# A state-space layer and a routed expert layer in one kernel: the router's weights made stationary, the routing stretch written out, products moved by half a step, experts spread over two more steps

## The chip, the cores and the metric

One core of a Trainium2 chip. It has five engines with queues of their own: TensorE (PE; its weight loads are listed as PEld), VectorE (DVE), ScalarE (ACT), GpSimd (POOL) and SyncE (SP), which here only issues DMAs. Each queue is worked off strictly in the order in which the program writes it, and engines wait for each other by semaphores. The metric is the device time of one execution in microseconds, the median of several runs; lower is better.

## The reference

The input is x, 4 sequences of 1024 tokens of 256 numbers, all float32. Two layers read the same normalised input, and both results are added to x:

```
xn  = layernorm(x)
out = x + mamba(xn) + moe(xn)

mamba: x_in, z = split(xn @ in_proj)                      # 512 channels each
       x_in  = silu(causal_conv4(x_in) + conv_b)
       delta = softplus(x_in @ x_proj_dt @ dt_proj + b)   # 512 channels
       B, C  = x_in @ x_proj_bc                           # 16 states each
       h[t]  = exp(delta * A) * h[t-1] + delta * B * x_in # per channel and state
       y     = sum_s h * C + D * x_in
       out   = (y * silu(z)) @ out_proj
moe:   logits = xn @ Wr + br                              # 32 experts
       the 8 largest sigmoid(logits) of a token, normalised, are its weights
       out = shared(xn) + sum over its 8 experts of weight * down(silu(gate) * up)
```

An expert has 256 -> 128 (gate and up) and 128 -> 256 (down). 4096 tokens with 8 experts each are 32768 rows of expert work.

## The kernel before, in words

The 4096 tokens are cut in 8 chunks of 512 (`CHUNKS`, `T`), a chunk in four blocks of 128 tokens (`TT`). The program has two parts.

The **routing stretch** comes first. For each chunk j the engines do: `norm_stats` and `norm` (VectorE; the inverse root by GpSimd's `make_rstd`), which fill the rows in `raw_rows[j % 4]`; `turn_x` (TensorE, eight transposes) and `copy_xT` (ScalarE); `router` (TensorE, L1192), which for each block of 128 tokens multiplies two halves of the turned tokens, as the stationary operand, with the router's weights, and adds the bias by a product of a row of ones with `router_b`; `take_logits`, `choose` (eight largest) and `weigh` (VectorE; the exponential is ScalarE's `router_exp`). `keep_rows` (SyncE) then writes the finished rows to DRAM (`row_store`). Beside it stand `fuse` / `keep_fused` (four products that fold the two dt projections into one matrix, `dt_fused`, through the banks `p_xd` and `p_side`), `constants` (VectorE's scaling of small weights, after all setup loads), and the whole preparation of chunk 0: the turned input (`turn_xn`), its projections (`in_proj`), the convolution (`convolve`, `tanh_conv`, `gate_x`), the B and C products (`b_and_c`, `turn_bc`), dt (`dt_proj`), softplus (`softplus_exp`, `softplus_back`, `softplus_rest`, `softplus_ln`, `softplus_sum`) and delta times x (`delta_x`, `turn_du`). The order is made by a loop over `ROUNDS` = 11 rounds that each engine runs for itself: round r does the statistics of chunk r, the transposes of chunk r - 1, the choice of chunk r - 2, the weights of chunk r - 3, and the dictionary `MEANWHILE` says which of chunk 0's side steps follow. Behind the rounds VectorE runs `route` (L946), which from the counts of all chunks works out each row's slot (`count_pairs` and `find_experts` on TensorE help), and then the last side steps (`AFTER_ROUTING`).

The **scan** comes second: 128 steps, 16 states for each of 8 chunks (`ALL_STEPS`; step n is chunk n // 16, state n % 16). In a step ScalarE makes four decays (`make_decay`) and four inputs (`make_uT`), TensorE turns the inputs into PSUM (`turn_u(n, 0..3)`), VectorE scans four blocks of channels (`scan(n, 0..3)`), TensorE turns the states back (`turn_h`), and VectorE adds them into y (`add_y`). Side work of the neighbouring chunks is done in between: `SIDE` and a `table` on each engine give, for a state s and a place 1 to 6 in the step, what is done there (kinds "post", "own" and "pre": for the chunk before, this one and the next). `beside(table, c, s, place)` issues it. `turn` numbers all fillings of the bank `p_side` in that order, so that filler (`filled`) and reader (`got`) agree.

In steps 0 to 35 GpSimd writes each row to its eight slots in DRAM by indirect DMAs, eight in a step (`spread_some`; 32 spare rows first, then 256 writes). From step `FIRST_MOE` = 38 on the experts run: 288 tiles of 128 slots, worked off in 144 pairs. A pair q is loaded by SyncE (`load_pair`), turned (`turn_tokens`, `take_xg`), multiplied (`gate_up`, then `gate` on ScalarE and `gated_up` on VectorE, then `down`), scaled (`take_down`), and added to the result by GpSimd's indirect DMAs (`add_pair`), which wait for the adds before them. `pairs_in(n)` deals the pairs to the steps up to `LAST_MOE`, in shares by state (`SHARE`, all 8); a step has one or two, `first` and `second` (on ScalarE `early` and, one step on, `late`).

The semaphores around the change: `c_act` counts ScalarE's exponential of A (`a_exp`), `fused` and `fused_kept` the folded matrices, `routed` the routers, `xs2` GpSimd's gated inputs, which `b_and_c` waits for.

## Time and profile before

| what | us |
|---|---|
| median of 3 runs | 1936.9 (1932.9 to 1939.19) |
| the profiled execution, its own time | 1935.57 |
| its span, first to last instruction | 1933.5 |
| busy: TensorE / VectorE / ScalarE / GpSimd | 1634.1 / 1328.2 / 1168.9 / 911.7 |
| mean granted TensorE clock | 0.918 |

The profile is of one execution. Times are in microseconds from its first instruction unless marked ns. A group of instructions is a line of the kernel with engine, operation, output and inputs, number of instructions, busy time, mean of one in ns, and behind the second bar the idle time of the engine just before them with what ended it. A float32 product of the program is two instructions on TensorE, so a pair's 18 products count double.

### The profile page before, as it was taken

The numbers are of one execution on the slowest core, as the hardware profiler recorded it, in microseconds if no ns is written. First come the engines' busy times: TensorE is split into PE (matmuls) and PEld (weight loads), VectorE is DVE, ScalarE is ACT, GpSimd is POOL, SyncE is SP. The second block draws the span as 40 slices with busy tenths as digits, with TensorE's granted clock in tenths as the row PEclk, the third lists the DMA queues.
The fourth block names the chain that finished last, engine by engine and source line by source line (L and its number), as shares of the span: only waits on it lengthen the run. The fifth ranks groups of instructions, "written<-read, shape, count | busy, mean of one in ns | idle before, by whom it ended". The sixth has DMA issues, their size and how long they took to land.

```text
span 1933.5 us, 30446 instructions
## 1 busy us (share of the span) xinstructions
PE 1634.1 (85%) x9804; PEld 1269.7 (66%) x9804; DVE 1328.2 (69%) x1894; ACT 1168.9 (60%) x2106; POOL 911.7 (47%) x790
## 2 busy tenths in 40 slices
PE   7873767585859898998989999799997998989975
PEld 4531544464546677877778777787777876778764
DVE  4644886678767856768567686667866677666793
ACT  1222775557556756667666676656776576665671
POOL 1123687877784434334444454444554344543420
PEclk9666988798979998999989999899998999999997
DMA  4337333343325666777767776687766776766770
GB/s 163 114 106 253 102 114 124 111 128 118 127 96 138 137 137 137 175 150 161 166 137 177 160 167 151 135 187 165 165 155 136 166 169 146 173 148 150 176 138 11
DMA packets 249547, 278.76 MB, mean 144 GB/s; under 512 B 99069, under 2 KB 201950, under 8 KB 248414
## 3 DMA queue, kind: packets, MB, share of 16 engines
q1 hardware_dynamic: 189214, 187.89, 35.8%
q0 software_dynamic: 60176, 88.94, 23.0%
q8 instruction: 79, 1.29, 0.3%
q14 instruction: 78, 0.64, 0.1%
HBM read 178.19 MB, written 107.05 MB: 148 GB/s over the span
## 4 chain that ended last, share of the span: by engine, by line
PE 32%; DMA 6%; issue 6%; DVE 5%; ACT 2%; POOL 2%; SPq 0%; POOLq 0%; DVEq 0%; ACTq 0%
PE p_gu L1417 7%; DMA out_y<-y_rows,token_of 5%; PE p_h L1380 4%; PE p_u L1390 4%; PE p_xd L1429 4%; DVE h L1113 3%; PE p_side L1275 2%; PE p_xd L1399 2%; PE p_side L1266 2%; PE p_gu L1409 2%; DVE y L1123 1%; PE p_side L1334 1%; DMA row_ring<-slot_store 1%; PE p_side L1242 1%; PE p_side L1314 1%
## 5 line engine op out<-in xcount | busy, mean ns | idle before, releaser
L543 POOL DMA_INDIRECT out_y<-y_rows,token_of x144 | 226.6, 1574 | 586.8 <-ACT y_rows L785 517.4
L1113 DVE TENSOR_TENSOR_SCAN h<-decay_sb,h_kept,p_u 128x512 f32<-128x512 f32 x256 | 321.5, 1271 | 142.8 <-PE p_u L1390 98.7
L1113 DVE TENSOR_TENSOR_SCAN h<-decay_sb,p_u 128x512 f32<-128x512 f32 x256 | 306.4, 1211 | 159.8 <-PE p_u L1390 103.3
L766 ACT ACTIVATE decay_sb<-delta,a_neg 128x512 f32<-128x512 f32 x512 | 364.8, 717 | 84.1 <-DVE h L1113 84.0
L1390 PE MATMUL p_u<-ident,u_area 128*128 128x128 f32 x2048 | 328.5, 286 | 103.0 <-DVE h L1113 75.9
L1390 PEld LDWEIGHTS p_u<-ident,u_area 128*128 128x128 f32 x2048 | 253.1, 147 | 193.5 <-DVE h L1113 71.7
L757 ACT ACTIVATE u_area<-du,bcT 128x512 f32<-128x512 f32 x512 | 356.9, 713 | 0.3
L1123 DVE SCALAR_TENSOR_TENSOR y<-p_h,bcT,y 128x512 f32<-128x512 f32 x512 | 354.6, 733 | 2.6 <-PE p_h L1380 2.1
L1380 PE MATMUL p_h<-ident,h 128*128 128x128 f32 x2048 | 311.8, 287 | 25.7 <-DVE y L1123 24.2
L1417 PE MATMUL p_gu<-area 128*128 128x128 f32 x2304 | 304.0, 282 | 0.0
L515 POOL DMA_INDIRECT slot_store<-row_ring,slot_of x256 | 258.4, 1009 | 75.2 <-issue 75.0
L1417 PEld LDWEIGHTS p_gu<-area 128*128 128x128 f32 x2304 | 274.5, 192 | 26.9 <-issue 9.2
L1380 PEld LDWEIGHTS p_h<-ident,h 128*128 128x128 f32 x2048 | 249.6, 148 | 42.4 <-DVE y L1123 33.9
L543 POOL DMA_INDIRECT odd_sum<-y_rows,token_of x144 | 223.3, 1551 | 59.4 <-issue 45.1
L785 ACT ACTIVATE y_rows<-p_xd,w_col 128x256 f32<-128x256 f32 x288 | 120.2, 469 | 125.8 <-PE p_xd L1429 122.7
L1429 PE MATMUL p_xd<-area 128*128 128x256 f32 x576 | 150.9, 385 | 4.6 <-ACT area L777 4.6
L1275 PE MATMUL p_side<-xnT,in_w 128*128 128x512 f32 x256 | 125.9, 615 | 5.6 <-DVE z_gate L1041 2.9
L1334 PE MATMUL p_side<-xs,dt_fused 128*128 128x512 f32 x256 | 123.5, 608 | 6.1 <-ACT delta L707 5.9
L777 ACT ACTIVATE area<-p_xd 128x512 f32<-128x512 f32 x144 | 85.8, 596 | 65.2 <-PE p_xd L1399 60.4
L1429 PEld LDWEIGHTS p_xd<-area 128*128 128x128 f32 x576 | 102.0, 193 | 29.1 <-issue 20.3
L1128 DVE SCALAR_TENSOR_TENSOR area<-area,p_gu 128x256 f32<-128x256 f32 x144 | 59.4, 413 | 75.9 <-ACT area L772 73.6
L1399 PE MATMUL p_xd<-ident,row_ring 128*128 128x128 f32 x576 | 88.2, 276 | 18.0 <-ACT y_rows L785 14.5
(172 smaller groups left out, 1824.7 us busy)
## 6 DMA issues: line engine op xcount, KB each, us to landing
area<-in_expert_w SPq DMA_DIRECT2D x288, 384.0 KB, 4.2
row_ring<-slot_store SPq DMA_DIRECT2D x144, 256.0 KB, 4.7
x_row<-row_store SPq DMA_DIRECT2D x8, 580.0 KB, 6.6
slot_store<-spare_row SPq DMA_DIRECT2D x1, 4640.0 KB, 18.2
row_ring<-row_store SPq DMA_DIRECT2D x8, 580.0 KB, 4.9
w_col<-slot_store SPq DMA_DIRECT2D x288, 0.5 KB
odd_sum<-spare_row SPq DMA_DIRECT2D x1, 4224.0 KB, 28.1
area<-in_x SPq DMA_DIRECT2D x8, 512.0 KB, 5.5
```

Of the source, the lines that this page charges most:

```text
L515: pool.indirect_dma_start(slot_store[:, :], bass.IndirectOffsetOnAxis(ap=slot_of[:, at:at + 1], axis=0), rows[j % 2][:, t, :], None).then_ ...
L543: pool.indirect_dma_start((io["out"], odd_sum)[j][:, :], bass.IndirectOffsetOnAxis(ap=token_of[:, k, j:j + 1].bitcast(U32), axis=0), y_row ...
L757: act.activation(u_area[:, m % U_SLOTS, :], du[:, t, :], ACT.Copy, scale=bcT[c % 2][:, t, s:s + 1])\
L766: act.activation(decay_sb[:, g % 2, :], delta[c % 2][:, g, :], ACT.Exp, scale=a_neg[:, s * G + g:s * G + g + 1])\
L1113: dve.tensor_tensor_scan(h[n % 2][:, g, :], decay_sb[:, g % 2, :], p_u[g % 2][:, :], initial, ALU.mult, ALU.add).then_inc(S["scan"], 1)
L1123: dve.scalar_tensor_tensor(out=tile, in0=p_h[t % 2][:, :], scalar=bcT[c % 2][:, t, NS + s:NS + s + 1], in1=tile, op0=ALU.mult, op1=ALU.add ...
L1275: mm = pe.matmul(p_side[:, :], in_w[:, k, m * P:(m + 1) * P], xnT[:, k, :], start=(k == 0), stop=(k == KM - 1))
L1334: mm = pe.matmul(p_side[:, :], dt_fused[:, g, m * P:(m + 1) * P], xs2[:, g, :], start=(g == 0), stop=(g == G - 1))
L1380: mm = pe.transpose(p_h[t % 2][:, g * P:(g + 1) * P], h[n % 2][:, g, t * P:(t + 1) * P], ident[:, :])
L1390: mm = pe.transpose(p_u[g % 2][:, t * P:(t + 1) * P], u_area[:, slot, g * P:(g + 1) * P], ident[:, :])
L1417: mm = pe.matmul(p_gu[q % 2][:, i * 2 * NI + j * P:i * 2 * NI + (j + 1) * P], w[:, at:at + NI], xgT[q % 2][:, k, j * P:(j + 1) * P], start ...
L1429: mm = pe.matmul(p_xd[:, j * DM:(j + 1) * DM], hid[q % 2][:, j * P:(j + 1) * P], w_tile[(2 * q + j) % W_RING][:, GU_COLS:W_COLS], start=Tr ...
```

## The change

Six edits.

1. Router: the weights (128 x 32) are the stationary operand and the 512 tokens the moving one, so that a chunk takes two products; ScalarE copies the 32 x 512 result and adds the bias (`take_lT`, new), and TensorE turns it back (`turn_logits`, new). The product with a row of ones is gone.
2. The routing stretch has no rounds any more. Each engine's queue is written out as a list of calls. Among other things `negate_a` is taken out of `constants`, which no longer waits for ScalarE; all four `fuse` use the bank `p_xd`; `route` stands before the last two `softplus_back`, the last `weigh` and `softplus_sum`; loads of chunks 4 to 7 stand behind `keep_rows` and `load_x_row`.
3. In the scan, `b_and_c` moves from (10, 1) and (10, 2) to (10, 2) and (10, 3), `turn_bc`, the first two dt products and their copies by as much; `dt_proj` 2 and 3 stay. `tanh_conv(2)` moves from (8, 3) to (9, 1).
4. On TensorE place 2 stands before `turn_u(n, 3)` instead of behind `turn_h(n - 1, 3)`.
5. On ScalarE `gate(late)` stands before `take_xg(late + 1)`; the first pair's `turn_tokens(0)` and `take_xg(0)` come a little later in their step.
6. `LAST_MOE` is 123 for 121, and two states have a share of 7 for 8. The pairs of chunks 2 to 7 are 17, 27, 27, 27, 27, 19 where they were 17, 28, 27, 28, 28, 16.

```
-SHARE = (8, 8, 8, 8, 8, 8, 8, 8, 8, 8, 8, 8, 8, 8, 8, 8)
+SHARE = (8, 7, 8, 8, 8, 8, 8, 8, 8, 8, 7, 8, 8, 8, 8, 8)
...
-LAST_MOE = 121
+LAST_MOE = 123
...
-            for r in range(ROUNDS):
-                if r >= 3:
-                    keep_rows(r - 3)
-                if 4 <= r + 3 < CHUNKS:
-                    load_x(r + 3)
-                if r == 3:
-                    load_x_row(0)
-                if r == 6:
-                    sp.wait_ge(S["c_pool"], 5)
-                    tail = slot_store[SURE * P:SLOTS, :].rearrange("(k p) r -> p k r", p=P)
-                    sp.dma_start(tail, spare_row[:, :].rearrange("p (o r) -> p o r", o=1)
-                                 .broadcast_to([P, TILES - SURE, ROW])).then_inc(S["spare_tiles"], 16)
+            keep_rows(0)
+            load_x(4)
+            load_x(5)
+            load_x_row(0)
+            load_x(6)
+            keep_rows(1)
+            keep_rows(2)
+            load_x(7)
+            keep_rows(3)
+            keep_rows(4)
+            keep_rows(5)
+            spare_tail()
+            keep_rows(6)
+            keep_rows(7)
...
+            make_rstd(0)
+            make_rstd(1)
+            make_rstd(2)
...
+            gate_x(3)(0)
+            softplus_rest(0)(0)
+            softplus_rest(1)(0)
+            number_rows(6)
+            number_rows(7)
+            softplus_rest(2)(0)
+            softplus_rest(3)(0)
...
+            def take_lT(j):
+                if j == 0:
+                    act.wait_ge(S["consts"], 16 * len(const_loads))
+                act.wait_ge(S["routed"], j + 1)
+                wait(act, S["lT_turned"], j - 1)
+                act.activation(lT[j % 2], p_gu[j % 2][0:NE, :], ACT.Identity, bias=router_b[:, :])\
+                   .then_inc(S["lT"], 1)
...
-                (8, 2): [("pre", take_x(3)), ("pre", tanh_conv(1))], (8, 3): [("pre", tanh_conv(2))],
-                (9, 2): [("pre", tanh_conv(3))], (10, 2): [("pre", take_bc)], (10, 3): [("pre", take_bcT)],
-                (11, 2): [("pre", take_dt(0))], (11, 3): [("pre", softplus_exp(0))], (12, 1): [("pre", take_dt(1))],
+                (8, 2): [("pre", take_x(3)), ("pre", tanh_conv(1))], (9, 1): [("pre", tanh_conv(2))],
+                (9, 2): [("pre", tanh_conv(3))], (10, 3): [("pre", take_bc)], (11, 1): [("pre", take_bcT)],
+                (11, 3): [("pre", take_dt(0))], (12, 1): [("pre", softplus_exp(0)), ("pre", take_dt(1))],
...
+            copy_xT(0)
+            take_lT(0)
+            copy_xT(1)
+            copy_xT(2)
+            router_exp(0)
+            take_lT(1)
+            copy_xT(3)
+            a_exp()
+            router_exp(1)
+            take_lT(2)
+            take_xnT(0)(0)
+            router_exp(2)
+            take_lT(3)
+            take_xnT(1)(0)
...
+            take_lT(7)
+            tanh_conv(3)(0)
+            take_bc(0)
+            take_bcT(0)
+            router_exp(6)
+            take_dt(0)(0)
+            softplus_exp(0)(0)
+            take_dt(1)(0)
+            softplus_exp(1)(0)
+            take_dt(2)(0)
+            softplus_exp(2)(0)
+            router_exp(7)
+            take_dt(3)(0)
+            softplus_exp(3)(0)
+            softplus_ln(0)
...
+                if late is not None:
+                    gate(late)
                 if late is not None and late + 1 < PAIRS:
                     take_xg(late + 1)
-                if late is not None:
-                    gate(late)
...
-                dve.wait_ge(S["c_act"], 1)
...
+            def negate_a():
+                dve.wait_ge(S["c_act"], 1)
+                dve.tensor_scalar(a_neg[:, :], a_neg[:, :], -1.0, None, ALU.mult).then_inc(S["c_dve"], 1)
...
+            norm_stats(0)
+            norm_stats(1)
+            norm(0)
+            norm_stats(2)
+            norm(1)
+            norm_stats(3)
+            constants()
+            norm(2)
+            take_logits(0)
+            choose(0)
+            weigh(0)
+            norm(3)
+            negate_a()
+            keep_fused(0)
+            norm_stats(4)
+            take_logits(1)
+            norm_stats(5)
+            norm(4)
+            choose(1)
+            keep_fused(1)
+            take_logits(2)
+            weigh(1)
+            choose(2)
+            norm_stats(6)
+            weigh(2)
+            take_logits(3)
+            convolve(0)(0)
+            choose(3)
+            norm(5)
+            keep_fused(2)
+            convolve(1)(0)
+            weigh(3)
+            take_logits(4)
+            norm(6)
+            choose(4)
+            weigh(4)
+            norm_stats(7)
+            convolve(2)(0)
+            take_logits(5)
+            norm(7)
+            choose(5)
+            keep_fused(3)
+            convolve(3)(0)
+            take_logits(6)
+            choose(6)
+            weigh(5)
+            take_logits(7)
+            weigh(6)
+            softplus_back(0)(0)
+            choose(7)
+            softplus_back(1)(0)
             route()
-            alone(table, -1, *AFTER_ROUTING)
+            softplus_back(2)(0)
+            softplus_back(3)(0)
+            weigh(7)
+            softplus_sum(0)
+            delta_x(0)(0)
+            delta_x(1)(0)
...
+                for i in range(KM):
+                    mm = pe.matmul(p_gu[k][0:NE, :], router_w[:, i, :], xT32[k][:, i, :],
+                                   start=(i == 0), stop=(i == KM - 1))
+                mm.then_inc(S["routed"], 1)
+
+            def turn_logits(j):
+                pe.wait_ge(S["lT"], j + 1)
                 for t in range(TT):
-                    out = p_gu[k][:, t * NE:(t + 1) * NE]
-                    for i in range(KM):
-                        pe.matmul(out, xT32[k][:, i, t * P:(t + 1) * P], router_w[:, i, :], start=(i == 0), stop=False)
-                    mm = pe.matmul(out, ones_row[:, :], router_b[:, :], start=False, stop=True)
-                mm.then_inc(S["routed"], 1)
+                    mm = pe.transpose(p_gu[j % 2][:, t * NE:(t + 1) * NE], lT[j % 2][:, t * P:(t + 1) * P],
+                                      ident[0:NE, 0:NE])
+                mm.then_inc(S["lT_turned"], 1)
...
-                (10, 1): [("pre", b_and_c(0))], (10, 2): [("pre", b_and_c(1))], (10, 3): [("pre", turn_bc)],
-                (11, 1): [("pre", dt_proj(0, 0))], (11, 2): [("pre", dt_proj(0, 1))],
-                (11, 3): [("pre", dt_proj(1, 0))], (12, 1): [("pre", dt_proj(1, 1))],
-                (12, 2): [("pre", dt_proj(2, 0))], (12, 3): [("pre", dt_proj(2, 1))],
-                (13, 1): [("pre", dt_proj(3, 0))], (13, 2): [("pre", dt_proj(3, 1))],
-                (15, 3): [("pre", turn_du(0))], (15, 4): [("pre", turn_du(1))], (15, 5): [("pre", turn_du(2))],
-                (15, 6): [("pre", turn_du(3))],
+                (10, 2): [("pre", b_and_c(0))], (10, 3): [("pre", b_and_c(1))], (11, 1): [("pre", turn_bc)],
+                (11, 2): [("pre", dt_proj(0, 0))], (11, 3): [("pre", dt_proj(0, 1))],
+                (12, 1): [("pre", dt_proj(1, 0)), ("pre", dt_proj(1, 1))], (12, 2): [("pre", dt_proj(2, 0))],
+                (12, 3): [("pre", dt_proj(2, 1))], (13, 1): [("pre", dt_proj(3, 0))],
+                (13, 2): [("pre", dt_proj(3, 1))], (15, 3): [("pre", turn_du(0))], (15, 4): [("pre", turn_du(1))],
...
+            turn_x(0)
+            router(0)
+            turn_x(1)
+            turn_x(2)
+            turn_logits(0)
+            router(1)
+            turn_logits(1)
+            router(2)
+            turn_x(3)
+            fuse(0)
+            fuse(1)
+            router(3)
+            turn_logits(2)
+            turn_xn(0)(0)
+            turn_x(4)
+            turn_xn(1)(0)
+            turn_w(0)
+            in_proj("x0", 0, 0)(0)
+            in_proj("x0", 0, 1)(0)
+            turn_logits(3)
+            fuse(2)
+            in_proj("x1", 1, 0)(0)
+            in_proj("x1", 1, 1)(0)
+            router(4)
+            turn_x(5)
+            in_proj("x2", 2, 0)(0)
+            in_proj("x2", 2, 1)(0)
+            turn_logits(4)
+            router(5)
+            fuse(3)
+            turn_x(6)
+            turn_logits(5)
+            router(6)
+            in_proj("x3", 3, 0)(0)
+            in_proj("x3", 3, 1)(0)
+            turn_x(7)
+            turn_logits(6)
+            router(7)
+            turn_logits(7)
+            b_and_c(0)(0)
+            b_and_c(1)(0)
+            turn_bc(0)
+            dt_proj(0, 0)(0)
+            dt_proj(0, 1)(0)
+            dt_proj(1, 0)(0)
+            dt_proj(1, 1)(0)
             count_pairs()
+            dt_proj(2, 0)(0)
+            dt_proj(2, 1)(0)
+            dt_proj(3, 0)(0)
+            dt_proj(3, 1)(0)
             find_experts()
-            alone(table, -1, *AFTER_ROUTING)
+            turn_du(0)(0)
...
+                beside(table, c, s, 2)
                 turn_u(n, 3)
                 if n >= 1:
                     turn_h(n - 1, 3)
-                beside(table, c, s, 2)
```

## Rows read from the trace of the kernel before

**Rows 1.** Stretches: length; busy PE, PEld, DVE, ACT, POOL; clock; DMA share; GB/s.

```profile
0.00:24.00 24.00, 12.69 (x38) 9.26 (x39) 7.88 (x32) 2.37 (x3) 5.22 (x20) 1.00 0.92 324
24.00:156.30 132.30, 102.74 (x332) 62.35 (x330) 66.73 (x267) 33.48 (x66) 23.29 (x29) 0.73 0.34 110
...
193.00:604.30 411.30, 296.68 (x1622) 212.77 (x1621) 311.36 (x348) 256.77 (x419) 319.25 (x327) 0.87 0.34 115
...
620.60:1852.80 1232.20, 1150.13 (x7471) 935.74 (x7469) 856.81 (x1106) 829.16 (x1547) 545.75 (x398) 0.97 0.71 156
1852.80:1896.00 43.20, 28.91 (x183) 21.89 (x181) 42.92 (x48) 28.37 (x44) 4.22 (x3) 0.92 0.56 107
```

**Rows 2.** Waits of VectorE, 24 to 193: total us, times, longest.

```profile
DVE scratch L1064 <- ACT scratch L669: 18.1, 2, 14.8
DVE shared_hgb L854 <- ACT a_neg L601: 16.8, 1, 16.8
```

**Rows 3.** Timeline of VectorE, 150 to 194: start, us, instruction.

```profile
151.32 0.43 DVE L1074 TENSOR_SCALAR sp_back<-scratch 128x512 f32<-128x512 f32 x1 [4.63 <-ACT scratch L714]
156.41 2.29 DVE L1081 TENSOR_TENSOR delta<-delta,scratch 128x2048 f32<-128x2048 f32 x1 [4.65 <-ACT scratch L720]
158.86 0.91 DVE L951 MEMSET area<- 128x1024 f32 x1 [0.16 <-issue]
...
179.49 2.34 DVE L1089 TENSOR_TENSOR scratch<-delta,xs 128x1024 f32<-128x1024 f32 x2
193.04 1.22 DVE L1113 TENSOR_TENSOR_SCAN h<-decay_sb,p_u 128x512 f32<-128x512 f32 x1 [11.21 <-ACT decay_sb L766]
```

**Rows 4.** Groups by line, 0 to 193: busy us, mean ns, idle before.

```profile
L1202 PE MATMUL p_gu<-router_w,h 128*128 128x32 f32 x128 | 28.8, 359 | 10.1 <-ACT h L592 10.1
...
L1203 PE MATMUL p_gu<-router_b,ones_row 1*128 1x32 f32 x64 | 17.7, 363 | 0.0
...
L1314 PE MATMUL p_side<-xs,bc_w 128*32 128x512 f32 x8 | 6.3, 959 | 0.0
...
L690 ACT ACTIVATE x_pad<-p_side 32x512 f32<-32x512 f32 x1 | 0.6, 586 | 12.4 <-PE p_side L1314 12.4
```

**Rows 5.** Groups of TensorE by line, 620 to 1853.

```profile
L1417 PE MATMUL p_gu<-area 128*128 128x128 f32 x2304 | 304.0, 282 | 0.0
...
L1429 PE MATMUL p_xd<-area 128*128 128x256 f32 x576 | 150.9, 385 | 4.6 <-ACT area L777 4.6
L1399 PE MATMUL p_xd<-ident,row_ring 128*128 128x128 f32 x573 | 87.9, 276 | 18.0 <-ACT y_rows L785 14.5 <-DMA row_ring<-slot_store 3.3
...
L1409 PE MATMUL p_gu<-expert_of,expert_b 64*128 64x256 f32 x288 | 70.9, 326 | 0.0
```

**Rows 6.** Timeline of TensorE, `fuse` in two banks.

```profile
35.07 6.67 PE L1211 MATMUL p_xd<-y 128*128 128x512 f32 x8 [0.41 <-DVE dt_fused L879]
41.57 3.60 PE L1211 MATMUL p_side<-y 128*128 128x512 f32 x8
```

**Rows 7.** Timeline of all engines, a VectorE product beside GpSimd and alone.

```profile
86.95 1.27 POOL L475 TENSOR_TENSOR xs<-xs,scratch 128x512 f32<-128x512 f32 x1 [0.95 <-ACT xs L683]
86.96 1.40 DVE L932 TENSOR_TENSOR aff_top<-aff,delta 128x128 f32<-128x128 f32 x1
...
107.07 0.29 DVE L932 TENSOR_TENSOR aff_top<-aff,delta 128x128 f32<-128x128 f32 x1
```

**Rows 8.** Groups of GpSimd by line, 193 to 604.

```profile
L515 POOL DMA_INDIRECT slot_store<-row_ring,slot_of x256 | 258.4, 1009 | 75.2 <-issue 75.0 <-ACT delta L707 0.2
```

**Rows 9.** Waits of TensorE, 620 to 1853.

```profile
PE p_u L1390 <- DVE h L1113: 20.1, 26, 5.2
...
PE p_xd L1399 <- ACT y_rows L785: 14.5, 4, 4.3
PE p_side L1314 <- POOL xs L475: 14.1, 5, 5.0
...
PE p_xd L1429 <- ACT area L777: 4.6, 4, 1.2
```

138 lines of the change are left out of this document (65 added, 73 removed), and 2 rows, old and new, of the table SIDE.

## The prediction

> **What bounds the kernel now.** I read the busy times by stretch first [rows 1]. Four stretches have four different limits. From 24 to 156 us, while tokens are routed, no engine is full: VectorE works 66.7 of 132.3 us, and TensorE's 102.7 are spent at a mean granted clock of 0.73, a mix of its two levels (1.2 and 2.4 GHz). From 193 to 604 us, steps 0 to 35, GpSimd works 319 of 411 us, not counting the gaps between its issues. From 621 to 1853 us, steps 38 to 121, TensorE works 1150.1 of 1232.2 us, 93.3%. From 1853 to 1896 us, the last six steps, VectorE is full (42.9 of 43.2) and TensorE works 28.9.
>
> Then the waits in the first stretch. VectorE stands still 16.8 us once, in front of the first constant, because `constants` waits for ScalarE's exponential of A, and that sits behind the second chunk's copy; and 18.1 us (14.8 in one piece) in front of a convolution [rows 2]. Both are matters of queue order. VectorE's own timeline gives the end of the stretch [rows 3]: the fourth `softplus_back` 151.32, `softplus_sum` 156.41, `route` from 158.86 to `delta_x` at 179.49, which takes 2.34, first scan 193.04. So 11.2 us lie between `delta_x` and the scan, and routing costs 193 us in all.
>
> **The routing stretch: the sum.** Router first. The 128 + 64 matmuls of L1202 and L1203 keep TensorE 28.8 + 17.7 = 46.5 us, 5.8 a chunk [rows 4]. The new router is two products with a 128x32 stationary operand and 512 columns; the nearest row is `b_and_c` (L1314), four such products in 6.3 us, so 3.1 a chunk. To that come a 32x512 copy with bias (L690: 0.59) and four small transposes, at most 4 x 0.28 by L1399's mean [rows 5]. TensorE so saves 5.8 - 3.1 - 1.1 = 1.6 us a chunk, 13 over eight. Little of it is on VectorE's path by itself; what counts is the order.
>
> I walk the new order of VectorE with these durations. The weights come when the first burst of DMA is over: 22 us (an estimate: the DMA engines are full, 0.92, up to 24 [rows 1], and the 1 MB of x4 and x5, the end of that burst, now waits behind `keep_rows(0)`). From there VectorE has the same 66.7 us of work before `softplus_sum`, less its waits of today, and new waits:
> (a) at `keep_fused(0)`. VectorE gets there 10.3 us after the weights, at about 33 (constants, a norm, logits, choose, weigh, a norm). TensorE must first do `turn_logits(0)`, two routers, `turn_logits(1)`, `turn_x(3)` and `fuse(0)` one after another, with one copy between: about 0.8 + 3.1 + 0.6 + 0.7 + 3.1 + 1.9 + 6.7 = 17 us from 27 on, at the lower clock, where eight instructions of `fuse` took 6.67; at the upper clock the next eight took 3.60 [rows 6]. It ends at 44: wait 11.
> The others are estimates, walked in the same way with the durations of the same instructions in the trace:
> (b) at `convolve(1)`, behind `fuse(2)` and two products of x: 3.
> (c) at `take_logits(7)`, since `router_exp(6)` stands on ScalarE behind `take_bcT`: 4.
> (d) at `softplus_back(0)` and `(1)`, each behind one dt product, copy and exponential: 2.5 + 3.
> (e) small ones, the count among them: 2.5.
> Sum 26. Then `route` 20.6. It now stands ahead of the last two `softplus_back`, `weigh(7)` and `softplus_sum`, which today are done before it. From the last back to the sum are 5.1 us today [rows 3]; now 8.8, as GpSimd has two backs' products to do in a row, with `weigh(7)` inside: 5.3 us of waiting for the logarithm. Then sum 2.3, `delta_x` 2.3, and 11.2 to the scan. GpSimd's products beside denser VectorE work: +3, below. First scan: 22 + 66.7 + 26 + 3 + 20.6 + 5.3 + 2.3 + 2.3 + 11.2 = 159.4, against 193.0: **-33.6**. Bounds: with TensorE at the upper clock (a) falls to 6 and the other waits from 15 to 10, and without collisions, the first scan is at 146; with it at the lower one in the bc, dt and count products as well (four products of eight instructions, each 3.1 longer by rows 6) +12, first scan 172.
>
> One price is from contention. A VectorE product of two SBUF operands (L932) took 1.40 us beside a GpSimd product of 1.27, 0.29 at another time [rows 7]: 1.1 lost. There are twelve such GpSimd products in the stretch, and eight of them now run beside work of VectorE that doesn't wait. I take three more collisions than today, +3; bounds 0 and +9. The Trainium skill ("SBUF — State Buffer", "Who interferes with whom") states that a VectorE instruction with two SBUF inputs and a GpSimd instruction that reads SBUF exclude each other for the whole instruction; by that rule each of the eight costs up to its 1.27, and the first scan would come at about 167, which speaks against packing them.
>
> Queues that the DMAs are moved past: x4 and x5 are asked for at about 32, behind `keep_rows(0)`, 13 us ahead of `norm_stats(4)` at 45; x6 waits for the landing of those rows, x7 for `weigh(2)`, both some 15 us ahead of their use. The tail of spare rows and the three large fills stay behind `keep_rows`; GpSimd asks for them only after 32 spare writes. I cost all at nothing; should a load take longer than its 13 to 15 us, VectorE waits for the rest.
>
> **Steps 0 to 35: 0.** GpSimd's 256 indirect writes of 1.01 us have 0.3 us of issue each between them, 75.2 in all [rows 8]; with its 319.3 busy us [rows 1] that is 394.5 of 411.3, 96%. The stretch begins with the first scan and moves with it. What the new places win on TensorE here is waiting for GpSimd again. Bounds -3 and +6.
>
> **Steps 38 to 122.** TensorE is the limit, so only its waits and its share of work count.
> `b_and_c` half a step later: TensorE waits 14.1 us (5 times, 5.0 at most) for GpSimd's last `gate_x` [rows 9]. The new place stands behind a pair's products and the transposes, more than 5 us later, so it goes in full; part should come back as a wait for the logarithm, whose GpSimd products stand behind the same adds. I take **-9**, bounds 0 and -14.
> Experts two steps longer: the pairs of a chunk fall from 28 to 27 in three chunks, and the last chunk takes 19 for 16. A pair costs TensorE (304.0 + 70.9 + 150.9 + 87.9) / 144 = 4.3 us [rows 5]. Two steps of 7.2 us, with 4.8 of TensorE work each (28.9 / 6), join the full stretch: 14.4 out of the end, 9.6 / 0.933 = 10.3 into it: **-4**, bounds 0 and -8.
> Side work ahead of the fourth scan input: the fourth scan comes up to 1.9 us later where nothing else holds it, the copies behind the side work 0.9 us earlier. TensorE's waits for scans are 20.1 us in all, 26 times [rows 9]; gain at most that, loss at most 1 us in some 25 steps. 0. `gate` ahead of `take_xg`, dt products bunched at (12, 1): TensorE waits 4.6 us for that chain [rows 9]; gain at most 4.6; if `softplus_back(0)` now stalls VectorE, 1 to 2 us in five chunks. 0. The 3 to 4 us before `turn_tokens` at a chunk's last step (14.5 in all, [rows 9]) stay: they come from ScalarE's logarithm, which isn't moved.
>
> **Sum.** -33.6 - 9 - 4 = -46.6. The profiled execution took 1935.6 us (span 1933.5); the median of the runs shown is 1936.9, 1.3 above. 1935.6 - 46.6 = 1889, and against the median **1890 us**.
>
> **Rivals.**
> Slow routing: TensorE stays at its lower clock and the collisions cost 9: first scan 172 to 178, 1902 to 1908 us. For it: the clock of 0.73 and more idling than today. Against: fewer TensorE instructions.
> The full stretch gives nothing: waits removed come back in the chain of adds, softplus and logarithm at the end of a chunk: 1890 + 13 = 1903. For it: GpSimd's adds are in order with those products. Against: 93.3% busy.
> All waits go: half of the 20.1 goes too, and the walk's short end holds: 1890 - 10 - 13 = 1867, so 1862 to 1876.
> Slower: the late bc and dt products push the logarithm past step 14, so that each chunk's du products, and the next chunk's first scan, come half a step (7.5 us) late at seven borders: +52, more than the 46.6 won: about 1942. It decides if the delay at (11, 3) is still there at (14, 2). Against: dt2 and dt3 keep their places.
>
> **Chances.** Forecast (1876 to 1901) 0.59; slow routing 0.15; no gain in the full stretch 0.09; all waits go 0.10; slower 0.04; the rest, near no change, 0.03. The range 1864 to 1912 leaves out the slow rival and the ends. About 0.3% (5.8 us) is what a measurement tells from no change: faster 0.93, within 0.02, slower 0.05.
>
> **What would show it.** First scan at 148 to 168; VectorE's 16.8 and 14.8 us waits gone, one of about 11 before `keep_fused(0)`; 411 us from first scan to the last indirect write; no wait of `b_and_c` for xs; six idle steps at the end become four of 7.2. It is wrong if the first scan comes after 178, if the stretch of GpSimd changes its length by over 6 us, or if a chunk with 27 pairs takes longer than 238 us.

## The result: 1859.8 us, below the predicted range

The changed kernel takes 1859.8 us (median of 4, 1858.1 to 1860.8) against 1934.9 us for the kernel before in the same comparison: a ratio of 0.960, 95% interval 0.958 to 0.962. Its profiled execution took 1860.8 us with a span of 1859.0; the span before was 1933.5. So the profiled span fell by 74.5 us where the sum had 46.6. The direction was right and the size was not: the time lies 4 us under the low end of the range. By stretches, the first scan comes 41.9 us earlier (33.6 forecast), steps 0 to 37 take 3.1 us longer (0) and steps 38 to 123 take 35.5 us less (13).

Busy time by stretch of the changed kernel: length; busy TensorE, its weight loads, VectorE, ScalarE, GpSimd; granted clock; share of the DMA engines; GB/s. The last three lines answer [rows 1].

```profile
24.00:100.00 76.00, 61.23 (x188) 25.00 (x188) 58.58 (x229) 26.77 (x58) 11.65 (x16) 0.86 0.36 115
...
151.10:565.60 414.50, 304.99 (x1615) 216.53 (x1614) 310.96 (x348) 258.33 (x420) 319.09 (x327) 0.86 0.38 128
581.70:1793.20 1211.50, 1152.94 (x7536) 941.67 (x7534) 864.46 (x1123) 842.83 (x1564) 548.04 (x398) 0.98 0.72 159
1793.20:1821.20 28.00, 17.04 (x118) 12.29 (x116) 28.00 (x32) 17.80 (x28) 4.23 (x3) 1.00 0.84 161
```

The same 76 us of routing in the kernel before, for the first line:

```profile
24.00:100.00 76.00, 61.82 (x216) 40.58 (x214) 43.42 (x176) 17.24 (x40) 7.23 (x13) 0.70 0.28 87
```

VectorE does 58.6 us of work in those 76 where it did 43.4. The stretch of GpSimd's writes kept its length (411.3, now 414.5, of which 3.8 is one slow issue of an output DMA). Steps 38 to 123 took 1247.0 us from first scan to first scan and now take 1211.4. TensorE's busy time in them fell from 1160.8 to 1152.9 us and its idle time from 86.2 to 58.6.

VectorE's waits in the routing of the changed kernel, from 20 us on: total, times, longest. They answer [rows 2].

```profile
DVE h L1177 <- ACT decay_sb L787: 11.2, 1, 11.2
DVE logits L970 <- ACT aff_e L618: 6.3, 1, 6.3
DVE sp_back L1138 <- ACT scratch L735: 5.3, 2, 3.1
DVE shared_hgb L915 <- DMA shared_ub<-in_shared_ub: 5.1, 1, 5.1
DVE delta L1145 <- ACT scratch L741: 3.2, 1, 3.2
DVE a_neg L939 <- ACT a_neg L622: 2.9, 1, 2.9
DVE dt_fused L943 <- PE p_xd L1317: 2.0, 1, 2.0
```

The 16.8 and the 14.8 us of [rows 2] are gone, and what came instead is smaller than forecast. VectorE's timeline (start, us, instruction) gives the end of the stretch, to be set beside [rows 3]: `route`, `softplus_sum`, `delta_x`, first scan at 151.1 instead of 193.0.

```profile
106.56 0.91 DVE L1015 MEMSET area<- 128x1024 f32 x1 [0.16 <-issue]
...
135.23 2.29 DVE L1145 TENSOR_TENSOR delta<-delta,scratch 128x2048 f32<-128x2048 f32 x1 [3.17 <-ACT scratch L741]
137.56 2.36 DVE L1153 TENSOR_TENSOR scratch<-delta,xs 128x1024 f32<-128x1024 f32 x2
151.13 2.33 DVE L1177 TENSOR_TENSOR_SCAN h<-decay_sb,p_u 128x512 f32<-128x512 f32 x2 [11.21 <-ACT decay_sb L787]
```

TensorE's waits in steps 38 to 123 of the changed kernel, which answer [rows 9]: `b_and_c` no longer waits for xs, 14.1 us before. Over the same steps the wait for scans was 21.8 us and is 19.1; the other half of what was won in waits comes in pieces of at most 3.4 us.

```profile
PE p_u L1497 <- DVE h L1177: 19.1, 20, 6.6
PE p_u L1497 <- ACT u_area L778: 16.4, 5, 3.3
PE p_xd L1506 <- ACT y_rows L806: 14.0, 4, 4.2
PE p_side L1451 <- ACT du L748: 4.7, 10, 0.7
PE p_xd L1506 <- DMA row_ring<-slot_store: 1.3, 3, 0.6
PE p_xd L1536 <- ACT area L798: 1.2, 5, 0.2
```

### The profile page after: what moved, and what is told of

Same layout as the page of the kernel before. It is cut to its first block, busy times and chain, and to the rows that moved or that the text cites. A ratio compares the mean times of both kernels' runs of the same rounds, so it can differ in the third digit from the quotient of the medians.

```text
span 1859.0 us, 30204 instructions
## 1 busy us (share of the span) xinstructions
PE 1601.1 (86%) x9676; PEld 1233.0 (66%) x9676; DVE 1322.5 (71%) x1894; ACT 1177.5 (63%) x2114; POOL 913.4 (49%) x789
## 4 chain that ended last, share of the span: by engine, by line
PE 53%; POOL 14%; issue 12%; DVE 9%; DMA 5%; ACT 5%; SPq 1%; POOLq 0%; DVEq 0%; ACTq 0%
PE p_gu L1524 11%; POOL slot_store L512 9%; PE p_u L1497 7%; PE p_h L1485 7%; PE p_xd L1536 5%; DVE h L1177 4%; PE p_side L1381 3%; DMA out_y<-y_rows,token_of 3%; PE p_side L1440 3%; PE p_side L1370 3%; PE p_xd L1506 3%; PE p_gu L1516 2%; DVE y L1187 2%; PE p_side L1346 1%; POOL sp_back L479 1%
## 5 line engine op out<-in xcount | busy, mean ns | idle before, releaser
L1524 PEld LDWEIGHTS p_gu<-area 128*128 128x128 f32 x2304 | 274.9, 192 | 29.1 <-issue 10.1
L793 ACT ACTIVATE area<-p_gu 128x256 f32<-128x256 f32 x144 | 54.6, 379 | 76.2 <-PE p_gu L1524 75.8
```

The source lines that it names most:

```text
L1524: mm = pe.matmul(p_gu[q % 2][:, i * 2 * NI + j * P:i * 2 * NI + (j + 1) * P], w[:, at:at + NI], xgT[q % 2][:, k, j * P:(j + 1) * P], start ...
```

## Experiments on the change itself

Medians are of four runs. Two kernels compared by medians are uncertain by some 5 us, so the span of the profiled execution and the length of steps 38 to 123 in it (from the scans' starts in the trace) stand beside them; where they disagree the text says so.

**Routing alone.** The changed kernel with `b_and_c`'s later place, the side work at place 2, the order of `gate` and the longer run of experts all put back:

```
-SHARE = (8, 7, 8, 8, 8, 8, 8, 8, 8, 8, 7, 8, 8, 8, 8, 8)
+SHARE = (8, 8, 8, 8, 8, 8, 8, 8, 8, 8, 8, 8, 8, 8, 8, 8)
...
-LAST_MOE = 123
+LAST_MOE = 121
...
-                (10, 2): [("pre", b_and_c(0))], (10, 3): [("pre", b_and_c(1))], (11, 1): [("pre", turn_bc)],
...
+                (10, 1): [("pre", b_and_c(0))], (10, 2): [("pre", b_and_c(1))], (10, 3): [("pre", turn_bc)],
...
```

> The changed kernel with edits 3 to 6 undone (b_and_c, place 2, gate, shares), so the kernel before with the router and the written-out routing stretch alone. If the two halves of the gain are independent: first scan at 151 us as in the changed kernel, the stretch of steps 38 to 121 again 1232 us with some 81 us of TensorE waits, and 1893 us in all (1934.9 less 42). Rival: the later start of the large fills or the new order also changes the scan part; then that stretch differs from 1232 by more than 5 us.

Measured 1890.7 us (1888.3 to 1894.6), span 1886.5, first scan 150.2, steps 38 to 123 in 1243.0 us. Both halves stand by themselves, as the theory had it. By spans the routing stretch is worth 47.0 us against 33.6 in the sum: 42.8 at the first scan, 1.7 in steps 0 to 37, 4.0 in steps 38 to 123, less 1.5 behind them. The rest of the change is worth 27.5 by spans and 31.6 by steps 38 to 123, against 13; the changed kernel's slow issue in steps 0 to 37 lies between the two.

**One small edit undone at a time.**

> The changed kernel with edit 3 undone: b_and_c, turn_bc, the first two dt products and tanh_conv(2) at their old places. Theory: the 14 us that TensorE waited for GpSimd's xs come back and nothing takes them up, 1874 to 1876 us. Rival, the prediction's own: a part of the wait only changes its name, as the chain of adds, softplus products and logarithm follows behind; then 1860 to 1869 us.

Measured 1867.5 us (1864.3 to 1872.1), span 1864.3, steps 38 to 123 in 1223.8. The wait for xs is back at 12.5 us in the lines below, and TensorE's wait for scans falls from 19.1 to 11.2 at the same time, so by medians, 7.7 us, and by spans, 5.3, undoing it costs less than its wait: the rival's time held. Steps 38 to 123 alone are 12.4 us longer, though; the span gains back the slow issue and small differences at both ends, so how much of the wait trades places is not settled.

```profile
PE p_side L1420 <- POOL xs L472: 12.5, 5, 4.3
PE p_u L1498 <- DVE h L1177: 11.2, 15, 5.6
```

> The changed kernel with edit 4 undone: place 2 again behind turn_h(n - 1, 3) on TensorE. Theory: this edit holds the part of the gain in the full stretch that the prediction put at nothing, 8 to 12 us: 1868 to 1872 us. Rival, the prediction's: 0 within 3 us, 1857 to 1863.

Measured 1861.8 us (1861.0 to 1863.1), span 1859.8: 2 us by medians, within the rival's 3. Its steps 38 to 123 took 1217.7 us, 6.3 more than in the changed kernel, so the edit may hold up to 6.

> The changed kernel with take_xg ahead of gate again (edit 5). TensorE's waits in front of down fell from 4.6 to 1.2 us with the change; if that is this edit, 1862 to 1864 us. Rival: the waits fell because the pairs sit in other steps; then within 1 us of 1860.

Measured 1861.2 us (1859.6 to 1866.0), span 1858.0, steps 38 to 123 in 1211.1: nothing.

**The longer run of experts undone** (`LAST_MOE = 121`, equal `SHARE`), and then **that edit alone on top of the routing**:

> The changed kernel with the experts ending at step 121 and with equal shares again, all else kept. Undoing the three other small edits one at a time cost 7.7, 2.0 and 1.4 us, 11 of the 30.5 us that lie between routing alone (1890.7) and everything (1860). Theory: the rest sits in the longer run of experts, 1876 to 1882. Rival, the prediction's price for it: 4 us, 1864 to 1866; then the four edits help each other and none of them holds the rest.

> The routing change with the longer run of experts and its shares, and none of the other three small edits. Undone alone that edit cost 11.7 us (1872.0 against 1860.3). Theory: it stands by itself, about as much here, 1890.7 - 11.7 = 1879 (1876 to 1882). Rival: by the prediction's price it gives 4 us, 1886 to 1888, and the other 8 come only together with the later bc and dt products.

Measured 1872.0 us (1870.1 to 1875.5), span 1873.7, without it; 1871.7 us (1866.8 to 1876.0), span 1874.0, with it alone. By spans the two halves of the change in the full stretch add up: 1886.5 with neither, 1873.7 with the bc, place and gate edits, 1874.0 with the experts' edit, 1859.0 with both, so 12.5 to 15.0 us each. By medians each gives 19 us when it comes first and 12 when it comes second; by the length of steps 38 to 123 (1243.0, 1231.2, 1231.1 and 1211.4) it is the other way, 12 first and 20 second. The order in which they come is thus not settled. Either way the experts' edit gives about three times or more of the 4 us predicted. Of the expected figures none was met: the first kernel came between theory and rival, the second 4 us below its theory.

**Two steps more with equal shares.**

```
-SHARE = (8, 7, 8, 8, 8, 8, 8, 8, 8, 8, 7, 8, 8, 8, 8, 8)
+SHARE = (8, 8, 8, 8, 8, 8, 8, 8, 8, 8, 8, 8, 8, 8, 8, 8)
```

> The changed kernel with experts until step 122 but equal shares in every step (28, 27, 27, 27, 27 and 19 pairs in the last six chunks, the 16 to 18 of the chunk before them aside). Theory: the two steps more are what counts, each pair taken out of the full stretch leaving its time there: 1858 to 1863. Rival: the two shares of 7 keep pairs out of the steps with the most side work, and TensorE's waits come back without them: 1865 to 1872.

Measured 1857.6 us (1852.9 to 1859.2), span 1850.6, steps 38 to 123 in 1210.2: the two shares of 7 give nothing.

**Two steps more again, and the same counts placed otherwise.** The first has `LAST_MOE = 125`, equal shares; the second keeps 17, 27, 27, 27, 27 and 19 pairs in the last six chunks as the changed kernel has them and moves only the steps that hold one pair:

```
-SHARE = (8, 7, 8, 8, 8, 8, 8, 8, 8, 8, 7, 8, 8, 8, 8, 8)
+SHARE = (12, 12, 12, 6, 6, 12, 12, 12, 6, 12, 12, 12, 6, 12, 12, 6)
```

> The changed kernel with experts until step 124 and equal shares: three pairs fewer in the four full chunks than its sister kernel with experts until step 122 (1857.6), three more in the last chunk. Theory: each pair moved still takes 6.8 us out of a full chunk and adds 1.8 to the last, as it did from step 120 to 122, where 20.5 us left four chunks and 5.3 came to the last: about 10 us won, 1845 to 1850. Rival: the last chunk's idle time is used up, and a pair moved gives TensorE's 4.3 us on one side and takes them on the other: 1853 to 1858.

> The changed kernel, experts until step 122, the same 27 pairs in each full chunk and 19 in the last, but the five steps of a chunk that hold one pair are now always steps 3, 4, 8, 12 and 15, the longest ones. Theory: how many pairs stand in a chunk sets its time and not which step holds one, 1855 to 1864. Rival: the time depends on the steps, since TensorE's waits differ by 10 us between layouts with equal counts: under 1852 or over 1868.

Measured 1873.0 us (1869.5 to 1875.6) and 1891.1 us (1887.4 to 1892.7): 15 us worse than its sister with more pairs taken out of the full chunks, and 31 us worse than the changed kernel at equal counts. Neither theory nor rival foresaw the first; in the second the rival held. Some of the first's loss is at the end: step 124 now holds experts, and the last four steps take 34.0 us for 28.1. In steps 38 to 123 its TensorE waits 35.4 us for scans where its sister waits 14.3. The theory that the count of pairs sets the time, which stood behind the prediction's price too, falls with both. The profiles show the place at work. Steps 38 to 121 of the second kernel, and then of the changed kernel (columns as above):

```profile
581.00:1803.60 1222.60, 1146.05 (x7390) 931.72 (x7389) 851.75 (x1100) 830.36 (x1534) 535.78 (x390) 0.97 0.70 155
```

```profile
581.75:1772.40 1190.65, 1133.32 (x7390) 924.36 (x7388) 847.07 (x1100) 827.10 (x1534) 535.66 (x390) 0.98 0.72 159
```

Both hold 7390 product records. The first takes 32.0 us longer: 12.7 of it is TensorE's busy time, at a granted clock of 0.97 instead of 0.98, and the other 19 are waits. Its waits from 580 us on, to be read against those of the changed kernel above (du 4.7, rows of tokens 1.3, `y_rows` 14.0):

```profile
PE p_xd L1506 <- ACT y_rows L806: 18.5, 5, 4.1
...
PE p_side L1451 <- ACT du L748: 10.7, 15, 0.8
PE p_xd L1506 <- DMA row_ring<-slot_store: 10.7, 11, 2.2
```

In the first, step 15 always holds one pair, and TensorE waits 2.1 to 2.2 us there between the four turns of du, where it waits 0.9 in a step 15 with two pairs: less expert work stands between them. The token rows come late above all at step 2, the third step in a row with two pairs. Both are read from where the waits stand; no run took one of them away by itself.

**The old router in the new order.** Weights moving and a bias product in each group again, at the places of the new router, without the copy and the turns of the logits:

```
-                for i in range(KM):
-                    mm = pe.matmul(p_gu[k][0:NE, :], router_w[:, i, :], xT32[k][:, i, :],
-                                   start=(i == 0), stop=(i == KM - 1))
+                for t in range(TT):
+                    out = p_gu[k][:, t * NE:(t + 1) * NE]
+                    for i in range(KM):
+                        pe.matmul(out, xT32[k][:, i, t * P:(t + 1) * P], router_w[:, i, :], start=(i == 0), stop=False)
+                    mm = pe.matmul(out, ones_row[:, :], router_b[:, :], start=False, stop=True)
...
```

> The changed kernel with the router of before (weights moving, a bias product in each of four groups) at the places of the new one; no copy and no transposes of the logits; the written-out order and the other edits stay. Theory: the order does the work and the router gives only TensorE's 1.6 us a chunk, little of it on VectorE's path: first scan 151 to 156, 1860 to 1865. Rival: the new router is why TensorE ran at a granted clock of 0.86 instead of 0.73 from 24 to 100 us, and without it the waits at keep_fused(0) and convolve(1) come back to the 14 us that were predicted: first scan 159 or later, 1868 to 1875.

Measured 1871.9 us (1869.7 to 1873.6), span 1871.8, first scan 164.5: 13.4 us later than with the new router. The rival held, in its time and in its waits. In front of `negate_a` and `keep_fused(0)` VectorE waits 10.1 and 2.9 us where it waited 2.9 and 2.0, and in front of the convolutions 7.6 us where it waited 1.0:

```profile
DVE a_neg L924 <- ACT a_neg L615: 10.1, 1, 10.1
DVE scratch L1113 <- ACT scratch L683: 7.6, 2, 6.7
...
DVE dt_fused L928 <- PE p_xd L1298: 2.9, 1, 2.9
```

The clock of the same 76 us must be read with care. Its mean is 0.88, no lower than the changed kernel's 0.86:

```profile
24.00:100.00 76.00, 68.79 (x270) 49.74 (x270) 52.69 (x216) 20.55 (x46) 11.03 (x16) 0.88 0.23 75
```

But the profile of this run has no record of the clock before 44 us and counts that time as full, and the durations say otherwise. The first line below is of this kernel; the other two are the same four products in the kernel before, in a stretch recorded at the upper level (31.76 us) and in one recorded at the lower (56.59):

```profile
31.23 1.06 PE L1289 MATMUL p_gu<-router_w,h 128*128 128x32 f32 x4
```

```profile
31.76 0.63 PE L1202 MATMUL p_gu<-router_w,h 128*128 128x32 f32 x4
...
56.59 1.06 PE L1202 MATMUL p_gu<-router_w,h 128*128 128x32 f32 x4
```

So from 26 us on TensorE stayed at the lower level until 44 us with the old router, and in the changed kernel only until 31. With that time at the lower level, the mean of the 76 us is 0.75 (an estimate from the recorded 0.84 of 44 to 100 us), near the 0.70 of the kernel before. The new order alone did not raise the clock; with the old router TensorE worked from 26.6 us on with no gap over 1 us and stayed low. The old router is also more work, 68.8 us busy of 76. The lines by group, first of this kernel and then of the changed one (busy us, mean ns, idle before), from 20 us on:

```profile
L1289 PE MATMUL p_gu<-router_w,h 128*128 128x32 f32 x112 | 21.8, 325 | 2.4 <-ACT h L606 2.4
...
L1290 PE MATMUL p_gu<-router_b,ones_row 1*128 1x32 f32 x56 | 14.2, 338 | 0.0
```

```profile
L1301 PE MATMUL p_gu<-h,router_w 128*32 128x512 f32 x28 | 16.3, 714 | 1.4 <-ACT h L605 1.4
...
L1308 PE MATMUL p_gu<-ident,z_tanh 32*128 32x32 f32 x16 | 2.1, 261 | 0.0
L1308 PE MATMUL p_gu<-ident,shared_hid 32*128 32x32 f32 x16 | 1.9, 244 | 1.5 <-ACT shared_hid L612 1.5
```

They leave out the first chunk's router, which runs at 13.5 us. With it the old router is 26.0 + 16.7 = 42.7 us and the new one 19.9 + 4.0 = 23.9. The new router saves 18.8 us of TensorE where the sum had 13, part of it by the earlier rise of the clock, and the first scan comes 13.4 us earlier by it.

## Experiments towards a faster version

**Ten writes moved up.** GpSimd stands still 13.17 us in step 0 of the changed kernel, with its eight writes done, until the first four scans end:

```profile
143.72 0.96 POOL L519 DMA_INDIRECT slot_store<-spare_row,spare_slot  x1 [0.30 <-issue]
157.85 0.18 POOL L557 COPY h_kept<-h 128x4 f32<-128x4 f32 x1 [13.17 <-DVE h L1177]
```

```
-for at in range(SPREAD_PER_STEP * n, SPREAD_PER_STEP * (n + 1)):
+first = SPREAD_PER_STEP * n + 10 * (n > 0)
+for at in range(first, SPREAD_PER_STEP * (n + 1) + 10):
```

> The changed kernel with 18 indirect writes in GpSimd's step 0 instead of 8 and the later ones moved up by ten; nothing else. Theory: up to step 37 GpSimd's writes are the bound and its wait of 13.2 us for the first scans is dead time in them: steps 0 to 37 fall by 10 to 13 us, 1847 to 1850. Rival: the landing of the writes or the scans set that stretch, and its length stays: 1858 to 1862.

Measured 1856.3 us (1851.7 to 1857.3), span 1855.5. Its last write ends at 546.7 instead of 565.6 us, 18.9 earlier:

```profile
545.74 0.96 POOL L512 DMA_INDIRECT slot_store<-row_ring,slot_of  x1 [0.30 <-issue]
546.70 0.20 POOL L558 COPY h_kept<-h 128x4 f32<-128x4 f32 x1
```

The median lies between theory and rival, yet nothing clear was won. Steps 0 to 37 take 426.5 us for 430.6, but the changed kernel's trace holds its slow issue there:

```profile
554.00 1.30 POOL L493 DMA_DIRECT2D out_y<-scratch  x1 [3.80 <-issue]
```

Kernels with the writes in their old places and no such issue took as long: 426.5 us with `b_and_c` put back, 426.7 without the experts' edit, 427.1 with equal shares. The 3.5 us by medians are within what these can tell, so the rival's length stood. The ten writes fill the gap, but from step 1 on each step still has its eight writes in GpSimd's queue ahead of the products for xs and the softplus, so the steps that wait for these come when they came; only behind the last write is time left over, and the experts' first step is fixed at 38. So GpSimd's sum of work did not by itself set the length, as the prediction had it. That its queue order did is read from the traces; no run moved the products themselves.

**Scan inputs at once.** Three moves on ScalarE, with `weigh(5)` ahead of `choose(6)` on VectorE: `router_exp(6)` ahead of `take_bc`, the first decays ahead of du, and at each chunk's border every copy of du followed by its scan input (`first_uT(t)` is `make_uT` for the next chunk's first step):

```
-                (15, 3): [("pre", take_duT(0))], (15, 4): [("pre", take_duT(1))], (15, 5): [("pre", take_duT(2))],
...
+                (15, 3): [("pre", take_duT(0)), ("pre", first_uT(0))], (15, 4): [("pre", take_duT(1)), ("pre", first_uT(1))], ...
...
-                    for t in range(TT):
-                        make_uT(n + 1, t)
...
```

> The changed kernel with three moves on ScalarE: router_exp(6) ahead of take_bc (and weigh(5) ahead of choose(6) on VectorE), the first two decays ahead of the copies of du, and at each chunk's border every copy of du followed at once by its scan input instead of four copies and then four inputs. Theory: VectorE's wait of 6.3 us for router_exp(6) goes, so GpSimd's first write comes at 127 instead of 133.5; TensorE's 16.4 us of waits for u_area at seven borders fall under 6, about 8 of it in the full stretch: 1844 to 1848. Rival: GpSimd's waits for the first scan and other waits take both up: 1856 to 1860.

Measured 1840.4 us (1839.0 to 1846.5), span 1837.3. TensorE's 16.4 us of waits for u_area in the full stretch became 7.2:

```profile
PE p_u L1495 <- ACT u_area L781: 7.2, 5, 1.4
```

Steps 38 to 123 fell to 1194.9 us. The first write of GpSimd came at 132.1 and not at 127: the 6.3 us for `router_exp(6)` went, and VectorE met most of the delay one place later, 10.9 us in front of the first backs of the softplus where it had waited 5.3. That expectation was wrong; steps 38 to 123 are 16.5 us shorter, and the whole came out 4 us under the theory's range.

**Combinations.** The first has the last two edits together, `FIRST_MOE = 37`, and the count and route of the pairs ahead of the dt products; the second also experts until step 124; the third is the early scan inputs with experts until step 124 and equal shares; the fourth is the early scan inputs with only the route moved. VectorE's order in it, in short:

```
-choose(6); take_logits(7); weigh(6); softplus_back(0)(0); choose(7); softplus_back(1)(0); route()
+choose(6); take_logits(7); choose(7); weigh(6); route(softplus_back 0 and 1 inside)
```

> The kernel of the early scan inputs (1840.4) with ten indirect writes moved up, experts from step 37, and the count and route of the pairs ahead of the dt products (choose(7) right behind take_logits(7); the first two backs of softplus inside route). Theory: GpSimd's first write falls from 132 to about 124 us and its last from 560 to about 535, and one step more of experts takes the time behind it: 1820 to 1830. Rival: steps 0 to 37 keep their length, as with the ten writes alone (which ended 18.9 us earlier and gave 4.0): 1832 to 1838.

> The same with experts until step 124. Theory: two steps more again take pairs out of the full stretch, 3 to 8 us below its sister kernel. Rival: the last adds of expert rows come later and the tail of 37.8 us behind the last scan grows by what is won: within 2 us of it.

> The kernel of the early scan inputs (1840.4) with experts until step 124 and equal shares. Theory: the two gains add, 1828 to 1836. Rival: the shorter chunk borders have taken what the pairs would give, 1838 to 1842.

> The kernel of the early scan inputs (1840.4) with the count and route of the pairs ahead of the dt products, and nothing else of the first combination that came out at 1850.7. Theory: GpSimd's first write comes at about 129 us instead of 132 and the first scan at 145 instead of 148: 1836 to 1840, so the other two edits (ten writes moved up, experts from step 37) made that combination slow. Rival: this edit did: 1846 to 1852.

Measured 1850.7 (1846.7 to 1851.6), 1845.2 (1840.1 to 1847.1), 1851.9 (1851.3 to 1856.5) and 1839.1 us (1838.5 to 1841.4). The first scan of the fourth came at 144.1 us, and it is the only one not slower than the 1840.4 it was built on. The others lost 5 to 12 us, though the writes of the first two end at 543 to 544 us; the first and the third missed theory and rival alike, and the second came 5.5 us under the first, as its theory had it. With experts in step 124 the last four steps take 33.8 to 34.0 us for 28.0, which is part of the loss of the second and third. All three also change which steps hold one pair, since `FIRST_MOE` and `LAST_MOE` shift that layout. That this is what they lost by was the guess behind the last two kernels.

**The layout chosen.** In the kernels so far, chunks of 27 pairs with the single ones at steps 0, 3, 7, 10 and 13 were among the shortest. Twelve parts for two pairs and six for one put them there in every chunk, at the same counts, on the fourth kernel:

```
+SHARE = (6, 12, 12, 6, 12, 12, 12, 6, 12, 12, 6, 12, 12, 6, 12, 12)
```

> The kernel with route ahead of the dt products (1839.1), the same 17, 27, 27, 27, 27 and 19 pairs, but the five steps with one pair are steps 0, 3, 7, 10 and 13 of every chunk. Theory: the layouts that moved from chunk to chunk (chunks of 222.6 to 230.6 us) held this one in the chunk that took 222.6; with it in all four the stretch loses 5 to 12 us: 1827 to 1834. Rival: chunks of one layout vary by as much for other reasons: 1836 to 1842.

> As its sister kernel, with one pair in steps 0, 3, 6, 10 and 13. Theory: the step of side work that is spared counts, and step 6 (weights and x turned) spares as much as step 7 (three products of x): within 4 us of its sister. Rival: a step apart is worth 5 us or more over the chunks, as level (31 us for three steps placed otherwise) would have it.

Measured 1827.1 us (1825.5 to 1828.8; ratio to the kernel before 0.944, 0.942 to 0.947) and, with step 6 for step 7, 1829.2 us (1828.4 to 1830.3). Both theories held, the first at the low end of its range. Steps 38 to 123 of the first, and of the kernel that it was made from:

```profile
573.70:1760.20 1186.50, 1142.20 (x7535) 934.48 (x7533) 866.01 (x1123) 843.96 (x1563) 548.71 (x398) 0.99 0.73 162
```

```profile
573.00:1772.90 1199.90, 1148.42 (x7536) 936.63 (x7533) 863.92 (x1123) 844.73 (x1564) 547.81 (x398) 0.98 0.72 160
```

13.4 us less for the same products, from the place of single pairs alone. This version, with the route first, the early scan inputs and this layout, beats both kernels: 32.7 us under the changed one.

## Why the prediction missed

Two steps failed. In the full stretch the term "experts two steps longer", -4, was three to five times too small, since it counted pairs and left out in which steps the single ones stand. In the routing stretch the waits for TensorE were priced at the lower clock, and the new router's own saving was held to be off VectorE's path; it is worth 13.4 us there.

**Routing: 33.6 predicted, 41.9 at the first scan and 47.0 over the whole span.** Term by term against 159.4: the weights came at 22.6 (22); VectorE's own work from there to `softplus_sum` was 69.2 us (66.7 and 3 of collisions); its waits ahead of `route` 19.4 (26); `route` with its waits 20.9 (20.6); the wait for the logarithm 3.2 (5.3); sum, `delta_x` and the 11.2 as forecast. VectorE's own work counts the gaps of under 0.2 us between its instructions. So the failed term is the waits, 6.6 us too many, and the logarithm 2.1. Within them (a), priced at 11, measured 2.9 + 2.0; (b), priced at 3, 1.0; (c) was 6.3 for 4; (d) 5.3 for 5.5. Step (a) took TensorE's lower clock for its chain, from [rows 6]. The chain ran like this (TensorE's timeline):

```profile
28.72 3.19 PE L1301 MATMUL p_gu<-h,router_w 128*32 128x512 f32 x4
...
33.04 1.90 PE L1301 MATMUL p_gu<-h,router_w 128*32 128x512 f32 x4
34.87 1.09 PE L1290 MATMUL p_u<-ident,u_area 128*128 128x128 f32 x8
35.80 3.60 PE L1317 MATMUL p_xd<-y 128*128 128x512 f32 x8
```

The first router here took the 3.1 us forecast, the second 1.9, `fuse(0)` 3.6 instead of 6.7: from 31 us on the clock was at its upper level. The bound "6, with TensorE at the upper clock" was the case. The choice went by the mean clock of 0.73 in [rows 1], which is that of an order with the old routers in it. With those the price of (a) was about right: in the new order with the old router its waits are 10.1 + 2.9 us for 11, and (b) is 7.6 for 3. In the three kernels the rises of the first 45 us came during `fuse` (before: from 19.4 us on, upper level by 24, and from 35.1 on, upper by 41; old router: from 42.3 on, upper by 44) or right after or during the new router (from 13.5 on, upper by 18 and down again in an idle stretch of 7.8 us; from 28.7 on, upper by 31), and not during the 12 us of old routers from 28.3 to 40.6 us. That these products are what raises the clock was not tested apart.

Costing the router's own 13 us as "little of it on VectorE's path" was wrong as well: the order alone, with the old router, brings the first scan 28.5 us forward, and the router the other 13.4. In the kernel before, VectorE's largest waits came from the queues' order [rows 2]; with these gone, TensorE is the supplier that the rest hangs on, so the same saving changed its worth. It was also too small: the sum priced the new router and its transposes at the lower clock, 3.1 + 1.1 us a chunk, and they took 23.9 us in eight, 3.0 each.

The collisions cost a little less than the 3 us taken. In the trace of the changed kernel a VectorE product beside one of GpSimd took 1.14 us, and 0.29 alone ten microseconds later, as in [rows 7]:

```profile
87.19 1.26 POOL L472 TENSOR_TENSOR xs<-xs,scratch 128x512 f32<-128x512 f32 x1 [3.10 <-ACT xs L704]
87.46 1.14 DVE L996 TENSOR_TENSOR aff_top<-aff,delta 128x128 f32<-128x128 f32 x1
...
97.39 0.29 DVE L996 TENSOR_TENSOR aff_top<-aff,delta 128x128 f32<-128x128 f32 x1
```

Six VectorE instructions between 70 and 132 us are stretched so, by 0.65 to 1.03 us each, 5.1 in all; in the kernel before it is four and 3.5 us, so the new order added 1.6. The Trainium skill's rule ("SBUF — State Buffer", "Who interferes with whom") that a VectorE instruction with two SBUF inputs and a GpSimd instruction that reads SBUF shut each other out for the whole instruction agrees with the four of the six that have two such inputs. The other two, additions to `aff_sum` with one input, were stretched too, from 0.17 to 1.06 and 0.82 us. The first scan at 167 that the prediction worked out by the rule did not come: all eight products at full length would be 10.2 us.

**Steps 0 to 37: 0 predicted.** 427.5 us before, 430.6 now, within the bounds. The reason given, GpSimd's sum of work, is not enough, as the ten moved writes showed: a gap of 13.2 us filled did not shorten the stretch. The 3.1 us more are the slow issue.

**`b_and_c` later: 9 predicted.** The wait for xs went in full, as said. "Part should come back as a wait for the logarithm" did not happen: `y_rows` stands at 14.0 for 14.5. Undone alone the edit costs 7.7 us by medians, 5.3 by spans and 12.4 by steps 38 to 123, on both sides of the 9. With the place and gate edits it is worth 12.8 to 15.0 by spans.

**Experts two steps longer: 4 predicted, bounds 0 and 8.** This step failed: 12.5 to 14.7 by spans, 12 to 19 by medians, 12 to 20 by steps 38 to 123. It spread TensorE's work at an unchanged 93.3% over a stretch two steps longer. The lengths between scans show otherwise: from the kernel without this edit to the changed one the four full chunks fell from 944.4 to 918.6 us, 25.8 for three pairs, and the last chunk rose from 175.3 to 179.3 for three. At [rows 5]'s 4.3 us a pair over 0.933 the first would have been 13.8. The rest is put down here to the layout that the new length and total happen to produce: in the kernel before, single pairs fell in steps 8 and 15 of full chunks, in the changed kernel in none. That the place decides is shown (31 us worse, 12 us better at equal counts); how the gain of this edit divides between count and place is not, since no run moved the one without the other in it.

**Place 2 and gate: 0 predicted, 2.0 and 1.4 measured by medians.** By steps 38 to 123 they are 6.3 and nothing. Of the rivals "all waits go" came nearest in time, 1862 to 1876, but not in kind: TensorE's waits for scans did not halve, 21.8 to 19.1 over the same steps.

## What to carry to other kernels

When an engine's work is changed in kind and in order, price it at the clock it will have then, and not at the mean of the old order; where the profile has no record of the clock, read the level from the durations of a repeated instruction. Ask anew who waits for whom: a saving on an engine that waits today may stand in large part on the path tomorrow. Where a fixed amount of work is dealt out over steps of unequal load, the count per chunk is not a price: look at which steps get the short share, and try a few layouts at equal counts before tuning anything else. Filling a gap on the engine that seems to bound a stretch won nothing here, where what the others wait for kept its place behind each step's work in the queue. And before a small gain is believed, look for a single slow instruction in the trace it is measured against.

## What the runs showed of the hardware

In the kernel before, a product of 128x32 (weights moving) took 0.41 us in stretches with a granted clock of 0.5, which is the level of 1.2 GHz, and 0.28 us at the full one, 2.4 GHz; four in a row took 1.06 and 0.63 us. Four products with 512 columns of the new router took 3.6 us at the lower level and 1.90 at the upper. So both follow the clock, the wide ones more. The means of 0.36 and 0.33 us of the two kernels are mixes of the levels. With the old router TensorE stayed at the lower level from 26.6 to 44 us though it had no gap over 1 us.

Single pairs moved between steps shifted TensorE's mean granted clock in the full stretch between 0.97 and 0.99 and its busy time for 7390 products by 12.7 us; the visible waits moved by 19.
